# Block 0's four head groups scored from unsplit q and k, moved straight between on-chip rows

## The edit

For block 0 q and k are no longer split. The rotation writes float32 tiles half0 and half1 (its subtraction on GpSimd, its addition on VectorE), and move_whole copies the rows of each head group with eight transfers to 16 rows per head; the scores multiply them as float32 with 16 rows instead of 48. Block 0 uses no scratch tensor. The first input block and the second half of wqkv are loaded or split in two pieces, the constants are waited for later, the first three weight tiles are handled at steps 8, 13 and 18 instead of 4, 7 and 10, the low parts of the other nine are made by VectorE instead of GpSimd, VectorE's merge stands ahead of the rotation's products in every step, and for block 0 the second output projection and the second transposition write the banks ps_ffn[0] and ps_ffn[1], with both transpositions read in one step. From block 1 on, the stores of a half's high and low parts are issued in one step.

```
 SPLIT_X = 17 - 32
 QK_LOAD = (13 - 16, 13 - 16, 3, 4)
 QK_STORES = 4 * 16
+
+WHOLE = 4
+MOVES = 8
 
 
 EARLY = (("P", 0), ("N", 0))
...
-RAW_STEP = (3, 6, 9) + tuple(FFN_AT + (4 * j - 6) // 3 for j in range(NRING, SLOTS))
+RAW_STEP = (7, 12, 17) + tuple(FFN_AT + (4 * j - 6) // 3 for j in range(NRING, SLOTS))
...
-            return 64 * (g // NQK + 1) + (20 * 16 if g % NQK == 0 else 0)
-
-        def first_group_high(eng, r):
+            return 64 * (g // NQK + 1) + (16 * MOVES - 64) * (2 if g % NQK == 0 and g > 0 else 1)
+
+        def halves_made(b, hf):
+
+            return 2 * b + hf - 1
+
+        def rotated(b, hf):
+
+            return 2 * (hf + 1) if b == 0 else 2 * b + hf + 3
+
+        def move_whole(eng, g, r):
 
             for j in range(2):
-                at = HALF * (r + 2 * j)
-                lo = SLOT * r
-                q, k = qk_hi[at:at + HALF].bitcast(F32), qk_hi[64 + at:64 + at + HALF].bitcast(F32)
-                eng.dma_start(qk_s[0][lo:lo + 16, 0, j].bitcast(F32), q).then_inc(qk_in[0], 16)
-                eng.dma_start(qk_s[0][lo + 16:lo + 32, 0, j].bitcast(F32), q).then_inc(qk_in[0], 16)
-                eng.dma_start(qk_s[0][lo:lo + 16, 1, j].bitcast(F32), k).then_inc(qk_in[0], 16)
-                eng.dma_start(qk_s[0][lo + 32:lo + 48, 1, j].bitcast(F32), k).then_inc(qk_in[0], 16)
-
-        def first_group_low(eng, r):
-
-            for j in range(2):
-                at = HALF * (r + 2 * j)
-                lo = SLOT * r
-                eng.dma_start(qk_s[0][lo + 32:lo + 48, 0, j].bitcast(F32), qk_lo[at:at + HALF].bitcast(F32)).then_inc(qk_in[0], 16)
-                eng.dma_start(qk_s[0][lo + 16:lo + 32, 1, j].bitcast(F32),
-                              qk_lo[64 + at:64 + at + HALF].bitcast(F32)).then_inc(qk_in[0], 16)
+                at, lo, i = HALF * (GH * (g % 2) + r + 2 * j), SLOT * r, g % NQK
+                src = half0 if g < 2 else half1
+                for qk in range(2):
+                    eng.dma_start(qk_s[i][lo:lo + HD, qk, j].bitcast(F32),
+                                  src[64 * qk + at:64 * qk + at + HALF]).then_inc(qk_in[i], 16)
+
+        def misc_bank(kind, b, n):
+
+            if b == 0 and n == 1 and kind in "PN":
+                return ps_ffn[0 if kind == "P" else 1]
+            return ps_misc
...
-            sp.wait_ge(qk_high, 1)
-            first_group_high(sp, 0)
-            sp.wait_ge(qk_low, 1)
-            first_group_low(sp, 0)
+            sp.wait_ge(rope_sum, 2)
+            move_whole(sp, 0, 0)
             sp.wait_ge(first_done, 6)
             sp.dma_start(xT_raw[:], xT[1]).then_inc(xT_in, 16)
-            store_high(0, 0)
-            store_low(0, 0)
-            load_qk(0, 1)
-            store_high(0, 1)
-            store_low(0, 1)
+            for r in range(2):
+                move_whole(sp, 1, r)
+            sp.wait_ge(rope_sum, 4)
+            for r in range(2):
+                move_whole(sp, 2, r)
             for j in range(NRING):
                 load_weights(0, j)
 
             for T in range(STEP_END):
+                for hf in range(2):
+                    b = att_block(T, QK_B[hf] + 3)
+                    if b is not None and b > 0:
+                        store_high(b, hf)
+                        store_low(b, hf)
...
-                if T == 2:
-                    load_qk(0, 2)
-                for hf in range(2):
-                    b = att_block(T, QK_B[hf] + 3)
-                    if b is not None and b > 0:
-                        store_high(b, hf)
-                    b = att_block(T, QK_B[hf] + 4)
-                    if b is not None and b > 0:
-                        store_low(b, hf)
+                if T == NT:
+                    sp.wait_ge(score_done, 2 * NT)
+                    for r in range(2):
+                        move_whole(sp, 3, r)
...
-                        mm = pe.matmul(ps_score[r][:, j * 2 * P:(j + 1) * 2 * P],
-                                       src[lo:lo + PARTS, 0, j, i * P:(i + 1) * P],
-                                       src[lo:lo + PARTS, 1, j, k0:k0 + 2 * P], start=True, stop=True)
+                        rows = slice(lo, lo + (HD if g < WHOLE else PARTS))
+                        q, k = src[rows, 0, j, i * P:(i + 1) * P], src[rows, 1, j, k0:k0 + 2 * P]
+                        if g < WHOLE:
+                            q, k = q.bitcast(F32), k.bitcast(F32)
+                        mm = pe.matmul(ps_score[r][:, j * 2 * P:(j + 1) * 2 * P], q, k, start=True, stop=True)
...
-                act.activation(bx_hi[:, kc, :], ps_misc[:, :], ACT.Copy).then_inc(bx_hi_ready, 1)
+                act.activation(bx_hi[:, kc, :], misc_bank("N", b, kc)[:, :], ACT.Copy).then_inc(bx_hi_ready, 1)
...
-            qk_top(0, 0)
-            act.wait_ge(qk_high, 1)
-            first_group_high(act, 1)
-            act.wait_ge(qk_low, 1)
-            first_group_low(act, 1)
-            qk_top(0, 1)
+            for cols in (slice(0, 2 * D), slice(2 * D, 3 * D)):
+                act.activation(wq_hi[:, 1, cols], wq_f[:, 1, cols], ACT.Copy).then_inc(wattn_hi, 1)
+            act.wait_ge(rope_sum, 2)
+            move_whole(act, 0, 1)
...
+            def weight_bottom(j):
+
+                dve.wait_ge(w_hi_ready, j + 1)
+                dve.tensor_tensor(ring_lo[j % NRING][:], ring_raw[j % NRING][:], ring_hi[j % NRING][:].bitcast(F32),
+                                  ALU.subtract).then_inc(w_split, 1)
...
+            def first_rotate(hf, dst):
+
+                first, second = ps_first["A", hf], ps_first["B", hf]
+                dve.wait_ge(first_done, 2 * hf + 1)
+                if hf == 1:
+                    dve.wait_ge(rope_sum, 2)
+                dve.tensor_tensor(rope_p[:, 0, :], first[:, :], cos_s[:], ALU.mult)
+                dve.tensor_tensor(rope_q[:, 1, :], first[:, :], sin_s[:], ALU.mult).then_inc(rope_read, 1)
+                dve.wait_ge(first_done, 2 * hf + 2)
+                dve.tensor_tensor(rope_q[:, 0, :], second[:, :], sin_s[:], ALU.mult).then_inc(sine_ready, 1)
+                dve.tensor_tensor(rope_p[:, 1, :], second[:, :], cos_s[:], ALU.mult).then_inc(rope_read, 1)
+                dve.wait_ge(rope_read, 2 * hf + 2)
+                dve.tensor_tensor(dst[:, 1, :], rope_p[:, 1, :], rope_q[:, 1, :], ALU.add).then_inc(rope_sum, 1)
+
+            first_rotate(0, half0)
+            first_rotate(1, half1)
...
+                a = att_block(T, PROJ_STEP[1] + 1)
+                if a is not None:
+                    residual(a, 1)
+                a = att_block(T, TURN_STEP[1] + 1)
+                if a is not None and a > 0:
+                    bx_low(a, 1)
+                if b is not None:
+                    for m in SILU_EARLY.get(f, ()):
+                        swish(b, m)
+                if T < STEPS * NB:
+                    merge(T)
...
+                for j in range(NRING, SLOTS):
+                    if T == RAW_STEP[j] + 1:
+                        weight_bottom(j)
...
-            qk_bottom(0, 1)
+            for hf, dst in ((0, half0), (1, half1)):
+                pool.wait_ge(sine_ready, hf + 1)
+                pool.tensor_tensor(dst[:, 0, :], rope_p[:, 0, :], rope_q[:, 0, :], ALU.subtract).then_inc(rope_sum, 1)
...
```

More of the change, by code:

```diff
@@ L288, in build @@
         lower_f, upper_f = sb("lower_f", [P, P]), sb("upper_f", [P, P])
-        half1_hi, half1_lo = sb("half1_hi", [P, 2, TB], F32R), sb("half1_lo", [P, 2, TB], F32R)
+        half0, half1 = sb("half0", [P, 2, TB]), sb("half1", [P, 2, TB])
         assert cursor[0] <= zone_h0_end
@@ L334, in build @@
         ps_half = (ps_tile[QK - 1], ps_y[0][0])
-        N_CONST = 11
+        N_CONST = 9
         const_in, const_set, zero_set = sem("const_in"), sem("const_set"), sem("zero_set")
+        turns_in, x0_in, x0_hi, x0_split = sem("turns_in"), [sem("x00_in"), sem("x01_in")], sem("x0_hi"), sem("x0_split")
         wattn_in = [sem("wq0_in"), sem("wq1_in"), sem("wo_in")]
@@ L346, in build @@
         qk_in = [sem(f"qk_in{i}") for i in range(NQK)]
-        v_ready = sem("v_ready")
+        v_ready, sine_ready = sem("v_ready"), sem("sine_ready")
         score_done, copied, merged, low_ready = sem("score_done"), sem("copied"), sem("merged"), sem("low_ready")
@@ L415, in _ @@
             sp.dma_start(wq_f[:, 0], wqkv[:, 0]).then_inc(wattn_in[0], 16)
-            sp.dma_start(xT_raw[:], xT[0]).then_inc(xT_in, 16)
+            for kc in range(KD):
+                sp.dma_start(xT_raw[:, kc], xT[0][:, kc]).then_inc(x0_in[kc], 16)
             sp.dma_start(wq_f[:, 1], wqkv[:, 1]).then_inc(wattn_in[1], 16)
-            for dst, src in ((cos_s, cos), (sin_s, sin), (bias_s, bias), (lower_f, lower), (upper_f, upper),
+            for dst, src in ((cos_s, cos), (sin_s, sin)):
+                sp.dma_start(dst[:], src).then_inc(turns_in, 16)
+            for dst, src in ((bias_s, bias), (lower_f, lower), (upper_f, upper),
```

(148 more changed lines are left out.)

## The program it belongs to

```
def attention(x, Wqkv, Wout):                 # x: 8 x 512 x 256, 16 heads of 16
    q, k, v = split(x @ Wqkv)
    q, k = apply_rope(q, k)
    allowed = (dist <= 0) & (dist >= -127)    # dist = key - query
    scores = where(allowed, q @ k.T / sqrt(16), -inf)
    return merge_heads(softmax(scores) @ v) @ Wout

x = layernorm(x + attention(x, Wqkv, Wout))
h = silu((x @ w1.T) * s1) * ((x @ w2.T) * s2)          # 256 -> 1024
h = gelu((h @ h1.T) * sh1)                             # 1024 -> 1024
h = gelu((h @ h2.T) * sh2)                             # 1024 -> 1024
return layernorm(x + (h @ w3.T) * s3)                  # 1024 -> 256
```

## Where the time went without the edit

| | before |
|---|---|
| median of 3 runs | 1310.13 us (1305.74 to 1311.02) |
| profiled execution | 1305.13 us, span 1303.3 us |
| PE busy | 1247.2 us, 96% of the span |
| VectorE, ScalarE, GpSimd busy | 801.5, 646.5, 535.3 us |
| PE's share of the chain that ended last | 88% |
| mean granted TensorE clock | 0.973 |

### Its profile

One profiled execution on the slowest core, in us unless ns is written; L12 is line 12 of the kernel. 1 busy time (PEld: TensorE's weight loads), 2 busy tenths in 40 slices (PEclk: granted clock), 3 DMA queues, 4 the chain that ended last, 5 costly groups with the idle time before them and its releaser, 6 DMA issues.

```text
span 1303.3 us, 21529 instructions
## 1 busy us (share of the span) xinstructions
PE 1247.2 (96%) x7140; PEld 988.3 (76%) x7140; DVE 801.5 (61%) x1498; ACT 646.5 (50%) x1857; POOL 535.3 (41%) x549
## 2 busy tenths in 40 slices
PE   5678999999999999999999999999999999999997
PEld 3445768777777777777777777788888888888886
DVE  5778745764765774775684672417767557557554
ACT  3665654643554564455364462247484373364332
POOL 2553765442452353353254571228734204204201
PEclk8768999999999999999999999999999999999999
DMA  5874599588578579579669977788895674674521
GB/s 142 249 204 97 158 304 314 186 254 272 192 209 296 192 205 307 173 208 300 214 183 311 316 281 250 282 290 309 280 407 169 207 275 157 205 272 159 178 97 49
DMA packets 111134, 298.32 MB, mean 229 GB/s; under 512 B 13552, under 2 KB 22384, under 8 KB 110896
## 3 DMA queue, kind: packets, MB, share of 16 engines
q1 hardware_dynamic: 110736, 296.55, 69.4%
q10 hardware_dynamic: 288, 0.39, 0.1%
HBM read 206.72 MB, written 81.00 MB: 221 GB/s over the span
## 4 chain that ended last, share of the span: by engine, by line
PE 88%; DMA 3%; POOL 3%; SPq 2%; ACT 2%; DVE 1%; issue 1%; ACTq 0%; DVEq 0%; POOLq 0%
PE bank L852 39%; PE bank L985 23%; PE bank L919 7%; PE bank L776 5%; PE bank L789 4%; PE bank L762 4%; PE bank L687 3%; PE bank L707 2%; PE bank L696 1%; POOL ring_lo L1604 1%; DMA ring_raw<-in_wffn 1%; DMA qk_d<-qk_lo 1%; PE bank L746 1%; DMA xT_raw<-in_xT 1%; ACT prob L1038 1%
## 5 line engine op out<-in xcount | busy, mean ns | idle before, releaser
L985 PE MATMUL bank<-op_hi,wc 128*128 128x512 f32 x880 | 281.4, 390 | 0.0
L1631 POOL TENSOR_TENSOR prob<-prob,inv 128x512 f32<-128x512 f32 x128 | 133.0, 1041 | 193.6 <-DVE inv L1299 193.6
L852 PE MATMUL bank<-h_hi,ring_hi 128*128 128x512 f32 x512 | 207.1, 405 | 3.3 <-POOL ring_lo L1604 2.9
L852 PE MATMUL bank<-h_hi,ring_lo 128*128 128x512 f32 x512 | 201.2, 393 | 0.0
L852 PE MATMUL bank<-h_lo,ring_hi 128*128 128x512 f32 x512 | 199.9, 390 | 0.0
L1038 ACT ACTIVATE prob<-merged_s,low 128x128 f32<-128x128 f32 x512 | 198.4, 398 | 0.2 <-DVE low L1279 0.2
L985 PEld LDWEIGHTS bank<-op_hi,wc 128*128 128x128 f32 x880 | 165.5, 188 | 33.4
L1028 ACT ACTIVATE merged_s<-bank 128x256 f32<-128x256 f32 x192 | 63.1, 381 | 253.5 <-PE bank L762 253.3
L985 PE MATMUL bank<-op_lo,wc 128*128 128x512 f32 x440 | 171.9, 391 | 0.0
L1275 DVE COPY_PREDICATED merged_s<-take_s,bank 128x256 f32<-128x256 uint8 x192 | 74.0, 439 | 89.8 <-ACT merged_s L1028 88.5
L1371 DVE TENSOR_TENSOR op_lo<-r,op_hi 128x512 fp32r<-128x512 f32 x112 | 96.7, 868 | 50.1 <-ACT op_hi L1117 49.9
(11 more groups left out here) (135 smaller groups left out, 2487.1 us busy)
## 6 DMA issues: line engine op xcount, KB each, us to landing
ring_hi<-w_hi_d SPq DMA_DIRECT2D x84, 512.0 KB, 5.3
ring_lo<-w_lo_d SPq DMA_DIRECT2D x84, 512.0 KB, 6.5
wc<-wc_d SPq DMA_DIRECT2D x84, 512.0 KB, 3.6
qk_s<-qk_d SPq DMA_DIRECT2D x124, 192.0 KB, 4.9
h_d<-h_s SPq DMA_DIRECT2D x64, 256.0 KB, 5.7
r<-h_d SPq DMA_DIRECT2D x64, 256.0 KB, 5.7
qk_d<-qk_hi SPq DMA_DIRECT2D x28, 512.0 KB, 6.6
wc_d<-wc SPq DMA_DIRECT2D x28, 512.0 KB, 5.3
```

Of the source, the lines that this page charges most:

```text
L852: mm = pe.matmul(acc[:, :], w, a, start=(first and n == 0), stop=(last and n == 2))
L985: mm = pe.matmul(ps_tile[m][:, :], wt, a, start=(o in OPENS and kk == 0 and n == 0), stop=(kk == QK - 1 and n == 2), skip_group_check=True)
L1631: pool.tensor_tensor(p[:], p[:], inv[T % 2][:].unsqueeze(2).broadcast_to([P, GH, P]), ALU.mult).then_inc(prob_ready, 1)
```

## Timing with the edit

The kernel now needs 0.69% more time.

The changed kernel takes 1318.57 us (median, 1317.13 to 1323.43) against 1311.02 us for the kernel before in the same comparison; ratio 1.0069, 95% interval 1.0051 to 1.0086. It is slower by 0.7%, and the interval leaves out 1; 1295 us was forecast.

What follows compares the result with a forecast made beforehand. TensorE was taken to set the end from the first feed-forward matmul on, so step 24's start and block 0's feed-forward idle time counted. Terms: 8 + 10 - 8 + 3 + 2 = 15 us less, 1295 us; range 1281 to 1306.

Steps and rivals of the forecast that it cites:

- What bounds the kernel: From the first feed-forward matmul on, TensorE sets the end; before it, block 0's sixteen score steps and eight more run.
- the sum: All terms of the prediction together: 8 + 10 - 8 + 3 + 2 = 15 us less, 1295 us.
- The start: Ahead of the first scores: no rounded copy and four transfers per queue instead of twelve, some 8 us less.
- The sixteen steps: Block 0's score steps, 27.02 to 90.01 us: 10 us gained, 8 us lost to unsplit float32 scores.
- shorter waits: In block 0's score steps: later weight handling, no scratch round trip, splits or later GpSimd copies, 10 us gained.
- The scores' part: Block 0's float32 scores: 1.4 us more per step, up to 22 us, more than half hidden, costing 8 us.
- The weight splits: After step 24, nine splits leave GpSimd for VectorE and PE's waits for ring_lo shrink: 3 us gained.
- The second bank: A second bank for block 0's last transposes and projections: 2 us gained.
- The named way to the slower side: Block 0's scores don't overlap and lie wholly in the loop: 3.5 us more per step, about 1319 us; slower 0.07.

## Afterwards

### Why the prediction was wrong

The main cause of the measured outcome is the order of work on VectorE. The change puts the merge of the scores ahead of the rotation's products of the next block; these stand in four of the sixteen steps of a block, through the whole first part. With that order undone and all else of the change kept, the kernel took 1294.4 us instead of 1318.57; with that order alone put into the kernel before, it took 1333.65 us instead of 1310.04. It costs some 24 us, and it turns a gain of 15.6 us (1310.04 less 1294.4) into a loss of 7.5 (1318.57 less 1311.02, the kernel before in the changed one's own comparison).

Point by point:

- **What bounds the kernel.** The prediction said that TensorE sets the end from the first feed-forward matmul on, and looked only at how much earlier that point comes and at block 0's idle time behind it. This is the step that failed. TensorE sets the end only while nobody makes it wait: the kernel before has one wait of 1.0 us and one of 0.3 between 250 and 920 us, the changed one four more of 1.9 us there and a fifth at 229 us, for the rotation's product rope_q. Ahead of that a projection waited 2.1 us for rope_q at 84 us, and block 0's transpositions 3.2 us at 124 us instead of the 1.8 with the order undone. The moved lines run for seven of the eight blocks, and the sum had no term for them, though the diff showed them. Even the point that the prediction watched came out late by them: the first feed-forward products ran at 127.93 us against 126.47 before, and at 116.32 with the order undone. The transposition wants the bank ps_misc, the rotation must read it first, and it now queues behind a merge that needs scores of the same step.
- **The size of one wait.** A wait of 1.9 us cost 2.2 or 2.3 us where the granted clock stayed high and 3.5 to 3.8 where it fell. In the changed kernel it was 1.00 from 327 to 333 us, TensorE was busy for 0.55 of the 2.40 us from 333.0 to 335.4, and then it was 0.67 on the mean of 335.4 to 340.5, that is partly 1.2 GHz and partly 2.4. The Trainium skill, page "TensorE: Matmul & The Clock Gate", section "HAM oscillation — how this bites in real kernels", describes a kernel that waits for a DMA in every round of its loop and starts at the slow clock again behind every one of these waits. The trace agrees for three of the five waits (four transpositions took 0.97, 1.11 and 1.11 us behind them, and 0.66 behind the other two).
- **The start.** Forecast: the first scores 8 us earlier, without the rounded copy and with four transfers per queue instead of twelve. They ran at 21.58 us instead of 27.02, 5.4 us earlier, and at 20.20, 6.8 us earlier, in the kernel with the order undone. The mechanism held. The 1.4 us between the two are there before any of this: the twelve products on zeros with which TensorE starts took 8.49 us in the one execution and 7.06 in the other (6.94 in the kernel before).
- **The sixteen steps.** Forecast 10 us gained by shorter waits and 8 lost to the float32 scores. With the order undone the sixteen steps from the normalisation of step 0 to that of step 16 took 62.2 us against 65.1 before, 2.9 less, near the net of 2. The scores' part is 3 to 6 us, less than the 8: with block 0's scores in one pass as well, the sixteen steps took 57.4 us and the kernel 1288.64 instead of 1294.4. So the gain by shorter waits was nearer 8 than 10 (2.9 plus 4.8).
- **The weight splits.** Forecast: 3 us, by shorter waits of TensorE for the low parts. Between the normalisations of steps 24 and 36 the kernel with the order undone takes 77.0 us against 82.6 before, 5.6 us; TensorE's waits for the low parts up to 210 us fell from 4.3 us to 1.9. The splits were not put back alone, so no run shows that all of the 5.6 us are theirs. A split takes 1.39 us on VectorE against 2.45 on GpSimd. The Trainium skill, page "Trainium Architecture — The Big Picture", section "The five engines, in one table", says that GpSimd is twice slower than VectorE at streaming elementwise work; by these numbers it is 1.8 times.
- **The second bank.** Forecast: 2 us, for block 0's second projection and transposition. Steps 20 to 24 took 22.7 us with the order undone against 24.5 before, 1.8 us, beside whatever else changed there; no run takes the second bank alone.
- **The sum.** For all that it listed the sum was nearly right (1295 forecast, 1294.4 measured with the order undone), in part by luck: the start and the shorter waits gave less than forecast, the scores cost less and steps 24 to 36 gained more, and these misses cancelled. It was wrong by the term that it lacked. The named way to the slower side, 1319 us through scores that don't overlap, has the measured time by accident. It took a step's float32 scores at four times 1.08 us, 4.3 us, and the sum at 2.2; the row of 1.08 us is one at the low clock, and the scores took 2.08 us at that clock, 1.13 at the high one and 1.73 on the mean (27.6 us in sixteen steps), so they did overlap and were cheap.

### What to carry to other kernels

When a diff reorders one engine's queue inside a loop, give every moved line a term over all the rounds of the loop, even when the change is about the first block. Ask which tile the moved work frees, who wants it next, and whether the work that now stands ahead waits for that same engine: if it does, a loop through two queues closes. Work that fills an idle wait (VectorE waiting for the scores) is free only as long as it stands ahead of that wait.

### What the runs showed that was not expected

A stall of 1.9 us in an otherwise full TensorE sometimes lowered its granted clock behind it and sometimes not: twelve products took 4.04 us behind one stall and 2.77 us behind another in the same execution. And twice the matmuls in sixteen score steps, 15.2 us more of PE busy time, cost only 3 to 6 us, and TensorE has idle time there: in the kernel with one pass it was busy for 104.6 of the first 130 us. That most of the longer scores went into such time is argued, not shown.

The kernel with the order undone was 2.4 us ahead of the changed one at step 0 already, with the same instructions up to there. 1.4 us of it are the twelve products on zeros at the start (7.06 against 8.49 us), 1.0 the first scores, which took 1.13 us in the one execution and 2.08 in the other. So a difference of 2 us between two profiled executions is not yet an effect of a change here.
